# Transformer blocks on one core: the projections ahead of the turned output, one filler matmul less, and the second cross block's context norm made earlier

## Chip, core and metric

The kernel runs on one core of a Trainium2 chip. A core has TensorE (PE, matrix products), VectorE (DVE), ScalarE (ACT), GpSimd (POOL) and SyncE (SP, which issues most transfers here). Each engine runs its own list of instructions in order; they wait for each other through counters. The time is that of one execution on the device in microseconds (us). "Same" and "slower" are judged against the kernel before.

## What is computed

Two transformer blocks one after the other on `x` (16 sequences of 64 tokens of 128 values), with a context `ctx` of the same shape and one condition vector per sequence; 16 heads of 8 values, feed-forward width 512, all in float32. Biases, modulations and gates are left out here where they don't matter:

```python
# block 0
x = x + attn(rope(norm(x) * (1 + g1) + b1), itself) @ sa_out
x = x + attn(rope(norm(x) * (1 + g2) + b2), rope(ctx @ k), ctx @ v) @ ca_out     # the context as it is
x = x + gelu((norm(x) * (1 + g3) + b3) @ w1) @ w2
# block 1
x = x + gate_a * (attn(norm(x) * (1 + sc_a) + sh_a, itself) @ W_proj)
x = x + attn(norm(x) @ W_qc, norm(ctx) @ W_kc, norm(ctx) @ W_vc) @ W_cproj       # the context's own norm
x = x + gate_m * (gelu((norm(x) * (1 + sc_m) + sh_m) @ W_mlp1) @ W_mlp2)
```

`norm` is mean and variance over the 128 values of a token, without weights.

## The kernel before

The work is cut into 48 items: six sub-blocks (SELF0, CROSS0, FFN0, SELF1, CROSS1, FFN1, in that order) by eight pairs of sequences (`PAIRS`). A pair is 128 tokens, so one 128x128 tile. Item g belongs to sub-block g // 8 and pair g % 8. `attention_index` (a in the code) counts the attention items alone; buffers are used in turn by it.

Every engine runs the same outer loop over steps t, and in step t it does the stages of several items: this is a software pipeline written out by hand. For an attention item g the stages are:

- steps g-2 and g-1: statistics on VectorE (`statistics`: `stats`, `mv`, `var`), the power -1/2 on GpSimd (`invert_deviation`: `rstd`), the normalised tile `z` (`normalise` on VectorE, or `scale_and_shift` on ScalarE in SELF0 and CROSS0).
- step g: `turn_input` on TensorE (transpose into `T_ps`), `modulate` on ScalarE (`xnT`).
- step g+1: `project` on TensorE (q and k into `QK_ps`, in SELF0 v into `VY_ps`, else v into `QK_ps`), rotation on VectorE (`turned`, `qkT`) in SELF0 and CROSS0, or `add_qk_bias` on ScalarE in block 1; `place_v` (`VM`).
- step g+2: `spread_q` on GpSimd (`QM`, two instructions of 128x512), `scores` on TensorE into `ST_ps`.
- step g+3: `column_maxima` (`mk`) and `join_maxima` (`mx`) on VectorE, then a small transfer by SyncE (`flat<-mx`).
- step g+4: `take_maxima` on TensorE (subtracts the maxima, from `flat`), `exponentials` on ScalarE (`P`), `weigh_values` on TensorE into `O_ps`.
- step g+5: `invert_sums` (`rden`) and `divide` (`o`) on VectorE, `turn_output` on TensorE (transpose of `o`), `copy_output` (`oT`) on ScalarE, or on VectorE for the last two items of a block.
- step g+6: `block_output` on TensorE into `VY_ps`, `gate_output` (`gy`, only SELF1 and FFN1) and `add_residual` (`x`) on VectorE.

Feed-forward items have `first_product` at g+2, `gelu` and `block_output` at g+5. So a step holds up to eight items, and the order of the calls within a step's body, which is the same for all steps, sets the order on each engine. In TensorE's body `turn_output(t - 5)` stands ahead of `project(t - 1)`; in ScalarE's, `copy_output(t - 5)` ahead of `modulate(t)`. They meet in steps 5 to 16 and 29 to 40. In SELF0 the v part of `project` also waits for the residual sum of the step (`x_ready`), as both use the bank `VY_ps`.

For CROSS1 the context has to be normalised as well. Before, that is done item by item: `sources(g)` returns `[x, ctx]`, and each of statistics, power and normalisation has two instructions instead of one, in steps 30 to 38. The counters then count two norms per item of CROSS1, which is what `norms_before` works out.

At the start, `raise_clock(n)` gives TensorE n products of 128x512 on a constant tile, which no one reads; each is two passes in the trace. It is called with 2 at the very start and with 2 behind the first modulation.

In the profile, L865 is the helper that issues nearly all matmuls, so these are told apart by their tiles; L983 is `take_maxima`, L1012 `turn_output`, L900 `turn_input`.

Of the kernel before, what the change touches and what calls it, by code (L numbers as in the profile page):

```python
# [143 lines left out]
def build(nc, x_d, ctx_d, ctxT_d, condT_d, w_d, lnw_d, wmod_d, vec_d, row_d, const_d, few_d, out_d):  # L144
    with ExitStack() as stack:
# [251 lines left out]
        def _(pool):  # L397
# [27 lines left out]
            def invert_deviation(g):  # L425

                before = norms_before(g)
                if g >= 2:
                    wait(pool, z_ready, norms_before(g - 1))
                for i in range(1 + (kind(g) == CROSS1)):  # L430
                    wait(pool, var_done, before + i + 1)
                    nc.gpsimd.tensor_tensor(rstd[:, g % 2, i:i + 1], var[:, g % 2, i:i + 1], minus_half[:],  # L432
                                            ALU.pow).then_inc(rstd_done, 1)
                if scaled(g):
                    pool.wait_ge(rstd_done, before + 1)
                    nc.gpsimd.tensor_scalar(shift[:, g % 2:g % 2 + 1], mv[:, g % 2, 0, 0:1], rstd[:, g % 2, 0:1], -1.0,
                                            ALU.mult, ALU.mult).then_inc(shift_ready, 1)
# [726 lines left out]
```

## Time and profile before

| | |
|---|---|
| three runs | 192.72 us median (191.49 to 193.91) |
| profiled execution | 192.76 us, span 190.9 us |
| busy in the span | TensorE 172.0, VectorE 151.0, ScalarE 127.2, GpSimd 122.2 us |
| transfers | 7.51 MB, most of them in the first sixth |

The span runs from the first to the last instruction; the rest of the execution's time, 1.9 us, lies around it. Busy times of engines overlap. A line of the timeline is one instruction, or several alike merged (x2, x4); the brackets say how long the engine stood idle before it, and what it then waited for.

### The profile page before, as it was taken

The page shows a single profiled execution, that of the slowest core. Times are in us where ns is not written, and L with a number is a line of the kernel's source. Part 1 is how long each engine was busy: PE and PEld are TensorE (multiplying, and loading weights), DVE is VectorE, ACT ScalarE, POOL GpSimd, SP SyncE. Part 2 cuts the span into 40 slices and gives each one's busy share as a digit, 9 for nine tenths or more (in the row PEclk, how much of TensorE's full clock was granted, in tenths as well). Part 3 has the DMA queues.
Part 4 walks back from the last instruction along what each step waited for, and adds up shares of the span by engine and source line. Part 5 has one row for each costly group of instructions (what it writes and reads, how often), then busy time and mean ns, then how long its engine had stood idle before and what let it go on. Part 6 is the DMA issues. An engine that isn't in the chain of part 4 may idle for free.

```text
span 190.9 us, 8041 instructions
## 1 busy us (share of the span) xinstructions
PE 172.0 (90%) x3040; PEld 120.6 (63%) x3040; DVE 151.0 (79%) x501; ACT 127.2 (67%) x361; POOL 122.2 (64%) x196
## 2 busy tenths in 40 slices
PE   6899968888899989989999898999999999888994
PEld 2466735555556555477997465665666665577994
DVE  5349987888989999979660988999999997968533
ACT  3647865666664565348788867877767777559861
POOL 4429475565867775632545988899888886834720
PEclk9999999999999999999999999999999999999999
DMA  5995000000000000000470000000000000000101
GB/s 147 382 400 152 2 7 7 5 2 7 5 2 9 5 5 5 7 3 5 92 135 0 2 5 5 9 3 7 5 7 5 2 5 10 5 7 0 31 27 55
DMA packets 8605, 7.51 MB, mean 39 GB/s; under 512 B 2900, under 2 KB 7288, under 8 KB 8568
## 3 DMA queue, kind: packets, MB, share of 16 engines
q1 hardware_dynamic: 8096, 6.83, 12.2%
q8 instruction: 24, 0.39, 0.8%
q10 hardware_dynamic: 472, 0.18, 0.5%
q14 instruction: 13, 0.11, 0.2%
HBM read 6.21 MB, written 0.54 MB: 35 GB/s over the span
## 4 chain that ended last, share of the span: by engine, by line
PE 41%; DVE 29%; issue 20%; DMA 5%; ACT 1%; POOL 1%; ACTq 0%; DVEq 0%; POOLq 0%
PE ST_ps L865 12%; PE QK_ps L865 11%; PE O_ps L865 6%; PE VY_ps L865 5%; DVE turned L725 4%; DVE mk L744 4%; DVE stats L694 3%; PE O_ps L1012 3%; DMA flat<-mx 3%; DVE o L776 3%; PE ST_ps L983 3%; DVE rden L767 3%; DVE mv L697 2%; DMA const<-in_const 2%; DVE mx L754 2%
## 5 line engine op out<-in xcount | busy, mean ns | idle before, releaser
L423 POOL TENSOR_TENSOR QM<-qkT,const 128x512 f32<-128x512 f32 x64 | 65.4, 1043 | 34.1 <-DVE qkT L736 16.2
L578 ACT ACTIVATE P<-ST_ps 128x1024 f32<-128x1024 f32 x32 | 32.7, 1023 | 38.3 <-PE ST_ps L983 38.3
L432 POOL TENSOR_TENSOR rstd<-var,minus_half 128x1 f32<-128x1 f32 x56 | 31.0, 558 | 21.9 <-DVE var L700 21.9
L744 DVE TRANSPOSE_TENSOR_REDUCE mk<-ST_ps 128x32 f32<-128x1024 f32 x32 | 40.0, 1249 | 3.0 <-PE ST_ps L865 2.5
L865 PE MATMUL QK_ps<-xnT,w 128*128 128x128 f32 x224 | 32.9, 281 | 0.6 <-ACT hT L599 0.5
L865 PEld LDWEIGHTS QK_ps<-xnT,w 128*128 128x128 f32 x224 | 28.2, 192 | 2.3 <-issue 1.7
L521 ACT ACTIVATE xnT<-T_ps,mod_shift,mod_scale 128x64 f32<-128x64 f32 x72 | 25.3, 409 | 3.3 <-PE T_ps L900 2.3
L865 PE MATMUL ST_ps<-QM,qkT 64*64 64x512 f32 x192 | 26.9, 614 | 0.4 <-ACT P L578 0.3
L865 PEld LDWEIGHTS O_ps<-VM,P 128*32 128x32 f32 x1536 | 15.4, 110 | 18.1 <-issue 17.8
L983 PE MATMUL ST_ps<-flat,negsel 128*128 128x512 f32 x64 | 23.4, 447 | 2.5 <-DMA flat<-mx 2.5
L1012 PE MATMUL O_ps<-const,o 128*128 128x128 f32 x32 | 10.4, 325 | 10.6 <-DVE o L776 9.9
L712 DVE TENSOR_SCALAR z<-x,mv,rstd 128x128 f32<-128x128 f32 x34 | 13.3, 393 | 7.3 <-POOL rstd L432 6.4
L865 PE MATMUL O_ps<-VM,P 128*32 128x18 f32 x1536 | 17.7, 187 | 0.0
L900 PE MATMUL T_ps<-const,z 128*128 128x128 f32 x56 | 14.6, 283 | 0.6 <-DMA const<-in_const 0.6
L1012 PEld LDWEIGHTS O_ps<-const,o 128*128 128x128 f32 x32 | 4.4, 139 | 16.5 <-DVE o L776 16.4
L754 DVE TENSOR_TENSOR mx<-mk 32x32 fp32r<-32x32 f32 x64 | 13.2, 207 | 2.0
L556 ACT ACTIVATE VM<-QK_ps 64x64 f32<-64x64 f32 x64 | 14.2, 222 | 0.6
L725 DVE TENSOR_TENSOR turned<-QK_ps,const 128x512 f32<-128x512 f32 (+1 forms) x16 | 8.9, 554 | 6.8 <-PE QK_ps L865 6.1
L694 DVE BATCH_NORM_STATS2 stats<-x 128x6 f32<-128x128 f32 x48 | 13.6, 283 | 0.3 <-DMA x<-in_x 0.3
L983 PEld LDWEIGHTS ST_ps<-flat,negsel 128*128 128x128 f32 x64 | 9.5, 188 | 4.8 <-DMA flat<-mx 3.8
L865 PE MATMUL VY_ps<-w,oT 128*128 128x128 f32 x64 | 12.4, 275 | 0.0
L900 PEld LDWEIGHTS T_ps<-const,z 128*128 128x128 f32 x56 | 7.9, 141 | 6.4 <-DMA const<-in_const 2.2
(87 smaller groups left out, 298.9 us busy)
## 6 DMA issues: line engine op xcount, KB each, us to landing
w<-in_w SPq DMA_DIRECT2D x2, 512.0 KB, 7.7
gate_rep<-gate_rows SPq DMA_DIRECT2D x2, 512.0 KB, 6.1
ctxT<-in_ctxT SPq DMA_DIRECT2D x1, 512.0 KB, 6.4
w<-in_w SPq DMA_DIRECT2D x2, 256.0 KB, 7.4
ctx<-in_ctx SPq DMA_DIRECT2D x1, 512.0 KB, 9.8
flat<-mx SPq DMA_DIRECT2D x32, 8.0 KB
out_x<-x SPq DMA_DIRECT2D x8, 64.0 KB, 1.5
w<-in_w SPq DMA_DIRECT2D x1, 448.0 KB, 5.6
```

The costliest lines, as they stand in the source:

```text
L423: nc.gpsimd.tensor_tensor(QM[:, a % 3, b], q, hp_mask, ALU.mult).then_inc(qm_ready, 1)
L432: nc.gpsimd.tensor_tensor(rstd[:, g % 2, i:i + 1], var[:, g % 2, i:i + 1], minus_half[:], ALU.pow).then_inc(rstd_done, 1)
L521: i = nc.scalar.activation(xnT[:, g % 3, 0, b], T_ps[:, S * b:S * b + S], ACT.Identity, scale=mod_scale[:, k, 2 * p + b:2 * p + b + 1], bi ...
L578: nc.scalar.activation(P[:, a % 2].rearrange("p b h s -> p (b h s)"), ST_ps[:, 1024 * (a % 2):1024 * (a % 2) + 1024], ACT.Exp, scale=SCALE ...
L694: nc.vector.bn_stats(stats[:, g % 2, i], src[:, p]).then_inc(stats_done, 1)
L725: nc.vector.tensor_tensor(turned[:, r % 2, :, 0:both].rearrange("p n a b s -> p n (a b) s"), QK_ps[:, 0:256 * both].rearrange("p (n a s) - ...
L744: nc.vector.tensor_reduce(mk[:, a % 2], ST_ps[:, 1024 * (a % 2):1024 * (a % 2) + 1024].rearrange("p (j q) -> p q j", q=32), AX.X, ALU.max, ...
L754: nc.vector.tensor_tensor(mx[32 * c:32 * c + 32, a % 2], mk[64 * c:64 * c + 32, a % 2], mk[64 * c + 32:64 * c + 64, a % 2], ALU.max).then_ ...
L865: return nc.tensor.matmul(out, lhsT, rhs, start=first, stop=last)
L900: mm = nc.tensor.transpose(T_ps[:, 128 * i:128 * i + 128], z[:, g % 2, i], ident)
L983: i = nc.tensor.matmul(ST_ps[:, at:at + 512], negsel[:, b], flat[:, a % 2], start=False, stop=True, skip_group_check=True)
L1012: nc.tensor.transpose(O_ps[:, 384:512], o[:, a % 2], ident).then_inc(o_turned, 1)
```

## The change

Four things:

1. TensorE: `project(t - 1)` comes ahead of `turn_output(t - 5)`. The second `raise_clock` has one product instead of two.
2. ScalarE: `modulate(t)` comes ahead of `copy_output(t - 5)`.
3. The context's norm for CROSS1 leaves the items' own norm. All eight pairs have buffers of their own (`ctx_stats`, `ctx_mv`, `ctx_var`, `ctx_rstd`, `ctx_z`). VectorE makes the statistics of pairs 0 and 1 at the end of step 19, of 2 and 3 in step 21, 4 and 5 in step 22, 6 and 7 in step 23, with one `var` for all; GpSimd makes one power of 128x8 in step 24; VectorE normalises four pairs at the end of step 25 and four at the end of step 26.
4. `turn_input` reads the context's half from `ctx_z`, and `norms_before` and `sources` go.

```diff
+CONTEXT_STEP = 19
+CONTEXT_STATISTICS = {CONTEXT_STEP: (0, 2), CONTEXT_STEP + 2: (2, 4), CONTEXT_STEP + 3: (4, 6), CONTEXT_STEP + 4: (6, 8)}
...
+            def invert_context_deviations():
+
+                pool.wait_ge(ctx_var_done, 1)
+                nc.gpsimd.tensor_tensor(ctx_rstd[:], ctx_var[:], minus_half[:].broadcast_to([128, PAIRS]), ALU.pow).then_inc(ctx_rstd_done, 1)
...
+                if t == CONTEXT_STEP + 5:
+                    invert_context_deviations()
...
@@ scalar
+                if valid(t) and not modulated_by_vector(t):
+                    modulate(t)
                 if attn(t - 5) and not copied_by_vector(t - 5):
                     copy_output(t - 5)
-                if valid(t) and not modulated_by_vector(t):
-                    modulate(t)
...
@@ vector
+            def context_statistics(first, last):
+
+                dve.wait_ge(loaded["ctx"], 16)
+                for p in range(first, last):
+                    nc.vector.bn_stats(ctx_stats[:, p], ctx[:, p]).then_inc(ctx_stats_done, 1)
+                for p in range(first, last):
+                    dve.wait_ge(ctx_stats_done, p + 1)
+                    nc.vector.bn_aggr(ctx_mv[:, p], ctx_stats[:, p]).then_inc(ctx_mv_done, 1)
+
+            def context_deviations():
+
+                dve.wait_ge(ctx_mv_done, PAIRS)
+                nc.vector.tensor_scalar(ctx_var[:], ctx_mv[:, :, 1], EPS[1], None, ALU.add).then_inc(ctx_var_done, 1)
+
+            def normalise_context(first, last):
+
+                dve.wait_ge(ctx_rstd_done, 1)
+                for p in range(first, last):
+                    nc.vector.tensor_scalar(ctx_z[:, p], ctx[:, p], ctx_mv[:, p, 0:1], ctx_rstd[:, p:p + 1],
+                                            ALU.subtract, ALU.mult).then_inc(ctx_z_ready, 1)
...
+                if t in CONTEXT_STATISTICS:
+                    context_statistics(*CONTEXT_STATISTICS[t])
+                if t == CONTEXT_STEP + 4:
+                    context_deviations()
+                if t in (CONTEXT_STEP + 6, CONTEXT_STEP + 7):
+                    normalise_context(4 * (t - CONTEXT_STEP - 6), 4 * (t - CONTEXT_STEP - 5))
...
@@ tensor
-                wait(pe, z_ready, norms_before(g) + 1 + (kind(g) == CROSS1))
+                wait(pe, z_ready, g + 1)
 
                 wait(pe, xn_ready, g)
-                n = 1 + (kind(g) == CROSS1)
-                for i in range(n):
-                    mm = nc.tensor.transpose(T_ps[:, 128 * i:128 * i + 128], z[:, g % 2, i], ident)
+                mm = nc.tensor.transpose(T_ps[:, 0:128], z[:, g % 2], ident)
+                if kind(g) == CROSS1:
+                    pe.wait_ge(ctx_z_ready, g % PAIRS + 1)
+                    mm = nc.tensor.transpose(T_ps[:, 128:256], ctx_z[:, g % PAIRS], ident)
                 mm.then_inc(t_done, 1)
...
-                if attn(t - 5):
-                    turn_output(t - 5)
                 if ffn(t - 5):
                     block_output(t - 5)
                 if attn(t - 1):
                     project(t - 1)
+                if attn(t - 5):
+                    turn_output(t - 5)
...
                 if t == -1:
                     modulation(0, 2)
-                    raise_clock(2)
+                    raise_clock(1)
```

TensorE's list in step 6, in SELF0. Before (`O_ps<-const,o` is the turned output, `QK_ps` the projection of q and k, `VY_ps<-w,xnT` its v part, `ST_ps<-QM,qkT` the scores):

```order
L900 MATMUL T_ps<-const,z 128x128 [waits xn_ready,z_ready]
L865 MATMUL VY_ps<-w,oT 128x128 [waits o_ready,v_ready]
L1012 MATMUL O_ps<-const,o 128x128 [waits o_divided]
L865 MATMUL QK_ps<-xnT,w 128x128 [waits roped,xn_ready]
L865 MATMUL QK_ps<-xnT,w 128x128 x3
L865 MATMUL VY_ps<-w,xnT 128x128 [waits x_ready,v_ready]
L865 MATMUL ST_ps<-QM,qkT 64x512 [waits qm_ready,p_ready]
```

After, the same place on TensorE:

```order
L924 MATMUL T_ps<-const,z 128x128 [waits xn_ready,z_ready]
L891 MATMUL VY_ps<-w,oT 128x128 [waits o_ready,v_ready]
L891 MATMUL QK_ps<-xnT,w 128x128 [waits roped,xn_ready]
L891 MATMUL QK_ps<-xnT,w 128x128 x3
L891 MATMUL VY_ps<-w,xnT 128x128 [waits x_ready,v_ready]
L1039 MATMUL O_ps<-const,o 128x128 [waits o_divided]
L891 MATMUL ST_ps<-QM,qkT 64x512 [waits qm_ready,p_ready]
```

The turned output has moved from ahead of the projection to between its v part and the scores; no wait was added or taken away.

VectorE's list from the end of step 26 into step 27, where the maxima of the first item of SELF1 (item 24) are made. Before:

```order
L697 BN_AGGR mv<-stats 128x2 [waits stats_done]
L700 TENSOR_SCALAR var<-mv 128x1 [waits mv_done]
L744 TENSOR_REDUCE mk<-ST_ps 128x32 [waits mx_ready,s_done]
L754 TENSOR_TENSOR mx<-mk 32x32 [waits flat_ready_0,max_done]
L754 TENSOR_TENSOR mx<-mk 32x32
```

After, the same place on VectorE:

```order
L700 BN_AGGR mv<-stats 128x2 [waits stats_done]
L702 TENSOR_SCALAR var<-mv 128x1 [waits mv_done]
L732 TENSOR_SCALAR ctx_z<-ctx,ctx_mv,ctx_rstd 128x128 [waits ctx_rstd_done]
L732 TENSOR_SCALAR ctx_z<-ctx,ctx_mv,ctx_rstd 128x128 x3
L764 TENSOR_REDUCE mk<-ST_ps 128x32 [waits mx_ready,s_done]
L774 TENSOR_TENSOR mx<-mk 32x32 [waits flat_ready_0,max_done]
L774 TENSOR_TENSOR mx<-mk 32x32
```

Four normalisations of the context now stand between the item's own statistics and `mk`.

VectorE's list from the end of step 19 into step 20, ahead of the last turned output of CROSS0. Before:

```order
L694 BN_STATS stats<-x 128x6 [waits z_ready,x_ready]
L697 BN_AGGR mv<-stats 128x2 [waits stats_done]
L700 TENSOR_SCALAR var<-mv 128x1 [waits mv_done]
L767 RECIPROCAL rden<-O_ps 128x16 [waits o_divided,av_done]
L776 TENSOR_TENSOR o<-O_ps,rden 128x128 [waits o_turned,rden_ready]
```

After, the same place on VectorE:

```order
L698 BN_STATS stats<-x 128x6 [waits z_ready,x_ready]
L700 BN_AGGR mv<-stats 128x2 [waits stats_done]
L702 TENSOR_SCALAR var<-mv 128x1 [waits mv_done]
L718 BN_STATS ctx_stats<-ctx 128x6 [waits loaded_ctx]
L718 BN_STATS ctx_stats<-ctx 128x6
L721 BN_AGGR ctx_mv<-ctx_stats 128x2 [waits ctx_stats_done] x2
L787 RECIPROCAL rden<-O_ps 128x16 [waits o_divided,av_done]
L796 TENSOR_TENSOR o<-O_ps,rden 128x128 [waits o_turned,rden_ready]
```

Four instructions of the context's statistics stand ahead of `rden` there.

## Rows read from the trace of the kernel before

**Rows 1.** The page: busy time by engine, and the chain of waits by engine.
```profile
PE 172.0 (90%) x3040; PEld 120.6 (63%) x3040; DVE 151.0 (79%) x501; ACT 127.2 (67%) x361; POOL 122.2 (64%) x196
...
PE 41%; DVE 29%; issue 20%; DMA 5%; ACT 1%; POOL 1%; ACTq 0%; DVEq 0%; POOLq 0%
```
**Rows 2.** Stretches: length, busy time of each engine, granted clock, DMA share, GB/s.
```profile
36.00:40.70 4.70, 4.11 (x92) 2.85 (x88) 3.90 (x12) 3.13 (x10) 2.82 (x4) 1.00 0.03 5
...
60.30:64.20 3.90, 3.48 (x87) 2.20 (x86) 3.52 (x11) 2.29 (x6) 2.84 (x5) 1.00 0.04 8
88.26:100.56 12.30, 12.20 (x100) 11.42 (x101) 8.64 (x39) 9.87 (x36) 5.40 (x12) 1.00 0.45 88
...
130.31:134.40 4.09, 3.91 (x93) 2.58 (x86) 3.96 (x16) 2.99 (x9) 4.01 (x7) 1.00 0.01 2
...
154.98:158.95 3.97, 3.90 (x93) 2.57 (x85) 3.17 (x11) 2.95 (x9) 2.96 (x5) 1.00 0.04 8
```
**Rows 3.** The list of waits: us in total, times, longest.
```profile
DVE turned L725 <- PE QK_ps L865: 6.1, 5, 3.5
```
**Rows 4.** Timeline of the start: start, length (us), engine, line, instruction.
```profile
6.83 3.76 PE L865 MATMUL ST_ps<-warm 128*128 128x512 f32 x4
...
7.50 0.70 ACT L521 ACTIVATE xnT<-T_ps,mod_shift,mod_scale 128x64 f32<-128x64 f32 x2 [0.86 <-DVE mod_shift L634]
...
10.59 1.08 PE L865 MATMUL QK_ps<-xnT,w 128*128 128x128 f32 x8
```
**Rows 5.** Matmuls by tile, 0 to 14 us: duration ns min/median/max, first and last start.
```profile
L865 PE MATMUL ST_ps<-warm x8: 1061/1061/1222, 1.4 to 9.5; 128*128 128x512 f32 x8
...
L865 PE MATMUL ST_ps<-ctxT,w x4: 592/592/595, 11.7 to 13.0; 128*128 128x512 f32 x4
```
**Rows 6.** Timeline of step 7, in SELF0.
```profile
38.50 0.33 PE L1012 MATMUL O_ps<-const,o 128*128 128x128 f32 x1 [0.59 <-DVE o L776]
...
38.90 0.29 DVE L820 TENSOR_TENSOR x<-x,VY_ps 128x128 f32<-128x128 f32 x1
...
39.76 0.69 DVE L725 TENSOR_TENSOR turned<-QK_ps,const 128x512 f32<-128x512 f32 x1 [0.57 <-PE QK_ps L865]
```
**Rows 7.** Timeline of step 12, in CROSS0.
```profile
59.99 0.29 DVE L820 TENSOR_TENSOR x<-x,VY_ps 128x128 f32<-128x128 f32 x1
...
60.40 0.42 DVE L725 TENSOR_TENSOR turned<-QK_ps,const 128x256 f32<-128x256 f32 x1
```
**Rows 8.** Timeline of steps 30 and 31: norms beside GpSimd.
```profile
120.95 0.28 DVE L694 BATCH_NORM_STATS2 stats<-x 128x6 f32<-128x128 f32 x1
...
121.56 0.27 DVE L700 TENSOR_SCALAR var<-mv 128x1 f32<-128x1 f32 x2
...
124.48 0.51 POOL L450 TENSOR_TENSOR gated_bias<-gate_rep,bias_rep 128x128 f32<-128x128 f32 x1
...
124.59 0.48 DVE L712 TENSOR_SCALAR z<-ctx,mv,rstd 128x128 f32<-128x128 f32 x1
```
**Rows 9.** Timeline of step 20, the last turned output of CROSS0.
```profile
87.62 0.26 DVE L767 RECIPROCAL rden<-O_ps 128x16 f32<-128x16 f32 x1
...
88.26 0.33 PE L1012 MATMUL O_ps<-const,o 128*128 128x128 f32 x1 [0.30 <-DVE o L776]
```
**Rows 10.** Timeline of steps 27 and 28, the first item of SELF1.
```profile
105.74 2.04 POOL L423 TENSOR_TENSOR QM<-qkT,const 128x512 f32<-128x512 f32 x2
...
105.86 1.25 DVE L744 TRANSPOSE_TENSOR_REDUCE mk<-ST_ps 128x32 f32<-128x1024 f32 x1
...
107.15 0.89 DVE L754 TENSOR_TENSOR mx<-mk 32x32 fp32r<-32x32 f32 x2
...
110.11 0.73 PE L983 MATMUL ST_ps<-flat,negsel 128*128 128x512 f32 x2 [1.20 <-DMA flat<-mx]
```
**Rows 11.** Timeline of step 33, in CROSS1.
```profile
130.31 0.73 PE L983 MATMUL ST_ps<-flat,negsel 128*128 128x512 f32 x2
...
131.84 0.40 DVE L754 TENSOR_TENSOR mx<-mk 32x32 fp32r<-32x32 f32 x2
```

More of the change, by code:

```diff
@@ L425, in invert_deviation @@
             def invert_deviation(g):
[L427 to L433, printed above, removed]
+                wait(pool, z_ready, g - 1)
+                wait(pool, var_done, g + 1)
+                nc.gpsimd.tensor_tensor(rstd[:, g % 2:g % 2 + 1], var[:, g % 2:g % 2 + 1], minus_half[:],
+                                        ALU.pow).then_inc(rstd_done, 1)
                 if scaled(g):
[L435 to L436 removed]
+                    pool.wait_ge(rstd_done, g + 1)
+                    nc.gpsimd.tensor_scalar(shift[:, g % 2:g % 2 + 1], mv[:, g % 2, 0:1], rstd[:, g % 2:g % 2 + 1], -1.0,
                                             ALU.mult, ALU.mult).then_inc(shift_ready, 1)
+            def invert_context_deviations():
+                pool.wait_ge(ctx_var_done, 1)
+                nc.gpsimd.tensor_tensor(ctx_rstd[:], ctx_var[:], minus_half[:].broadcast_to([128, PAIRS]), ALU.pow).then_inc(ctx_rstd_done, 1)
             def add_bias(g):
@@ L674, in rope_context @@
                                         ALU.add).then_inc(ctx_summed, 1)
-            def sources(g):
-                return [x] + [ctx] * (kind(g) == CROSS1)
             def statistics(g):
-                p, before = g % PAIRS, norms_before(g)
+                p = g % PAIRS
                 if g == 0:
@@ L685, in statistics @@
                     dve.wait_ge(loaded["x"], 16)
-                if g == CROSS1 * PAIRS:
-                    dve.wait_ge(loaded["ctx"], 16)
                 wait(dve, x_ready, g - PAIRS + 1)
-                if g >= 2:
-                    wait(dve, z_ready, norms_before(g - 1))
-                for i, src in enumerate(sources(g)):
-                    nc.vector.bn_stats(stats[:, g % 2, i], src[:, p]).then_inc(stats_done, 1)
-                for i, src in enumerate(sources(g)):
-                    dve.wait_ge(stats_done, before + i + 1)
-                    nc.vector.bn_aggr(mv[:, g % 2, i], stats[:, g % 2, i]).then_inc(mv_done, 1)
@@ L698, in statistics @@
-                for i, src in enumerate(sources(g)):
-                    dve.wait_ge(mv_done, before + i + 1)
-                    nc.vector.tensor_scalar(var[:, g % 2, i:i + 1], mv[:, g % 2, i, 1:2], EPS[LAYER[kind(g)]], None,
-                                            ALU.add).then_inc(var_done, 1)
+                wait(dve, z_ready, g - 1)
+                nc.vector.bn_stats(stats[:, g % 2], x[:, p]).then_inc(stats_done, 1)
+                dve.wait_ge(stats_done, g + 1)
+                nc.vector.bn_aggr(mv[:, g % 2], stats[:, g % 2]).then_inc(mv_done, 1)
```

39 lines of the change are left out of this document (24 added, 15 removed).

## The prediction

> **What bounds the kernel now.** I read the page's first part and the chain of waits first [rows 1]: TensorE is busy for 172.0 us of a span of 190.9, but the chain that ends last is only 41% TensorE; 29% is VectorE. So the bound changes from stage to stage, and I looked at one step of each by stretches of the timeline [rows 2]. In a SELF0 step (4.70 us) TensorE works 4.11 us and VectorE 3.90. In a CROSS0 step (3.90) they work 3.48 and 3.52. From 88.26 to 100.56 us, the feed-forward block, TensorE works 12.20 of 12.30 us: whatever holds it up there is lost. In the first six steps of CROSS1 (130.31 to 134.40) VectorE is at 3.96 and GpSimd at 4.01 of 4.09; once the context norm has run out (154.98 to 158.95) VectorE is at 3.17 of 3.97 and GpSimd at 2.96. The reader is to see that neither engine is full in SELF0: they wait for each other in turn. The chain there reads VectorE `o`, TensorE's turned output, the projection, VectorE `turned`. The list of waits has the price: VectorE waits 6.1 us for projections, in 5 waits, 3.5 of it once at the start [rows 3], so 2.6 us over steps 5 to 8.
>
> **The change, part by part, in order of time.**
>
> *One filler matmul less at the start.* The four passes of the second pair run from 6.83 to about 10.4 us, and the projection of item 0 begins at 10.59, while its operand `xnT` was made from 7.50 to 8.20 [rows 4]. Two of the four passes go, half of about 3.5 us: 1.7 us. But a 512-column pass takes 1061 ns there and 592 ns in the context projection behind it [rows 5]: the first is the pace of the 1.2 GHz level, the second that of 2.4, although the windows show a granted clock of 1.00 all through. The eight records of the projection, 1.08 us at the high level [rows 4], would now run mostly at the low one, 0.9 us more. I take -0.8, between 0 and -1.7. 1.7 needs the rise to come earlier too.
>
> *Projection ahead of the turned output, SELF0.* The projection's operand is a step old, so it no longer waits for `o`. VectorE's idle time ahead of `turned` was 0.57 us per step [rows 6] and 2.6 us in steps 5 to 8. Next late is TensorE itself: the V part of the projection waits for the residual sum `x` (0.29 us from 38.90 [rows 6]), and the turned output and the scores now stand behind it. From there TensorE has some 4.2 us of its own work to the next V, so the step shrinks from 4.7 to about 4.2, not to VectorE's 3.90. With 0.87 us in step 5 and 0.5 in each of the three others: -2.4, between -1.5 and -2.8.
>
> *CROSS0.* No V part and no wait for `x`. `x` ends at 60.28 and `turned` starts at 60.40 [rows 7]: 0.12 us idle, and up to 0.08 more because VectorE starts an instruction that waits for nothing a little ahead of the last one's end. 8 steps by 0.16: -1.3, between -0.8 and -1.6. VectorE remains the bound. The scores can no longer move up far, as they also wait for ScalarE's `P`.
>
> *ScalarE's order.* `xnT` ahead of `oT` costs `oT` up to 0.7 us. In attention steps weigh_values has the scores ahead of it and this is covered. In step 18 only a first product stands between, and weigh_values starts about 0.5 us later; nearly all of that hides behind the wait for the transfer of `flat`. +0.1, at most 0.5.
>
> *Context statistics at the end of steps 19, 21, 22, 23.* Two bn_stats and two bn_aggr take 0.61 us (120.95 to 121.56 [rows 8]). In step 19 they stand right ahead of `rden` of step 20 (87.62), then `o`, then TensorE's turned output at 88.26, which already waited 0.30 us for it [rows 9], and the full TensorE stretch begins there. All of it is lost: +0.6. In steps 21 to 23 VectorE has 3.6 us to spare in the 12.30 of [rows 2], and TensorE waits for results of a step before: 0. GpSimd's power of 128x8 at step 24 has no row; the 128x1 power is a plain single one, so the bound is from one to eight of those; the idle time of GpSimd in that stretch (6.9 of 12.30 us) covers it: 0, at most +0.7 should eight be paid in full.
>
> *Context normalisation, four in step 25, four in step 26.* The first four fall in idle time. The other four stand between `var` and `mk` of item 24, whose maxima, transfer and subtraction are the chain (110.11, after TensorE stood still for 1.20 us [rows 10]). Alone they are 0.25 us each. But the first meets GpSimd's `QM`, which starts at 105.74, before them. [rows 8] show how a tensor_scalar with both operands in SBUF fares beside GpSimd: `z<-ctx` from 124.59 ends at 125.07, 0.08 behind GpSimd's instruction (to 124.99). So the first waits for the first half of `QM`, to 106.8, three more take it to 107.6, and `mk` starts 1.7 us late. Of that, 0.5 is given back: `mx` took 0.89 us there instead of 0.40, because it stood behind the second half of `QM` [rows 10]. +1.3. The low end is 0.5 (no wait at all), the high end 3.7: each normalisation lets the next half of `QM`, then the next bias instruction, go ahead, and `mx` then meets the following `QM`.
> The Trainium skill (SBUF — State Buffer, "Who interferes with whom") says that a VectorE instruction in a two-port mode, tensor_scalar among them, and a GpSimd instruction exclude each other, and "Whoever issues first gets the shared pair for the whole instruction". By a bandwidth view the four would cost 0.5 net, by this rule 1.3 or 3.7; the trace's rows side with the rule, which speaks against this placing.
>
> *Steps 29 to 40.* VectorE, which is full there, loses up to 0.8 us per step in steps 30 to 37 (3.96 against 3.17 where neither context norm nor gate is made [rows 2]), GpSimd loses one power, and the turned output no longer holds the projection. What is late next is a loop that the change leaves alone: subtraction (130.31), output product, gate, `mx` (131.84, 0.40 long) [rows 11], the transfer of `flat`, the next subtraction. That is 1.93 us plus the transfer, and the transfer took 2.07 us where it was waited for (108.04 to 110.11 [rows 10]); 2.16 (132.24 to 134.40) is an upper bound here. So 3.9 to 4.09 against 4.09: for a transfer of 2.0, 0.15 per step by 8 steps, -1.2. In steps 38 to 40 there is no gate; there `mx` cannot start before `QM` is through: 3.8 against 3.97, 3 steps, -0.4. Step 29: -0.2. Together -1.8, between -0.7 and -2.8.
>
> **Sum.** -0.8 -2.4 -1.3 +0.1 +0.6 +1.3 -1.8 = -4.3. The profiled execution took 192.76 us (span 190.9), the median of the runs shown is 192.72, so the sum can be made against either: 188.5 us, 2.2% less. I take differences under 2% as what a measurement of this kernel can't tell from no change.
>
> **Rivals.**
> 1. *The four normalisations alternate with GpSimd's instructions.* For: gated_bias, 0.51 us instead of 0.46, got in between two consecutive normalisations [rows 8]. Against: there GpSimd had asked first. It costs 3.7 instead of 1.3: 190.9 us.
> 2. *The second half doesn't shorten.* The transfer of `flat` takes 2.16 and, with `QM` blocking `mx`, takes the place of VectorE's work. Then only 0.3 of the 1.8 stays: 190.0 us. For: a two-step loop that passes `QM` leads to 3.8 at best. Against: where TensorE waited, the transfer was nearer 2.0.
> 3. *Slower: TensorE reaches its high level late.* What it did before it rose was dense work from 5.85 us on with the filler in it. If 1.7 us less filler puts the rise off, the steps behind run at half pace, and each us of that costs half a us. Without the start the sum is -3.5 and 1.7 comes from the filler, so slower begins when the rise is put off by over 10 us, to some 21 us; at 15 us it would be 195.0. Against: projections and context products follow at once, as dense as the filler.
> The Trainium skill (TensorE: Matmul & The Clock Gate, "What's actually happening") has it that the throttled state is the default and that activity releases it; by that rule the products in the filler's place count as well, and the rise stays where it was.
> 4. *The order frees nothing:* the V part's wait for `x` pins TensorE so that SELF0 keeps its 4.7 us. Then -2.4 is gone: 190.9 us. Against: `x` waits for nothing that now comes later.
>
> **How the numbers follow.** Forecast 0.58; rival 1 0.17; rival 2 0.14; rival 3 0.04 (nearly all of it slower than before); rival 4 0.07. The forecast's own range is 186.4 to 190.0, and of its 0.58 some 0.42 lie under 188.9, the 2% line; the good ends of the others (a small step-26 cost beside rival 2, a large start gain beside 4) give 0.08 more. So faster 0.50, same 0.46, slower 0.04. The range 186.4 to 191.4 takes in rivals 1, 2 and 4 and leaves out rival 3 and the ends where all bounds fall on one side.
>
> **What would show it.** Right: the first rotation of item 0 about 0.8 us earlier; SELF0 steps of 4.2 and CROSS0 steps of 3.7 us; no wait of `turned` for the projection; the turned output of item 15 about 0.6 us later against its step; `mk` of item 24 1.7 us behind `var`; steps 30 to 37 of 3.95. The prediction fails if SELF0 steps stay over 4.5, if 512-column passes are still at 1061 ns after 11 us, if steps 30 to 37 fall to 3.7 (then the transfer is shorter than I take it), or if `mk` of item 24 comes 3 us late.

## The result, and the profile after

The changed kernel takes 194.43 us in the median of 20 executions (192.54 to 197.89), beside 192.7 us (190.97 to 195.19) for the kernel before on the same chip: ratio 1.0075, 95% interval 1.0045 to 1.0106. It is 0.75% slower, which is under the 2% below which the prediction takes a difference for none; the forecast of 188.5 with its range to 191.4 missed. Ratios here compare executions of like state, so they can differ from the quotient of the medians. The profiled execution took 193.49 us, its span 191.7.

The subtraction of the maxima is done once per attention item, so its starts measure the kernel from end to end (us, one profiled execution each; "item 16" and on are counted by `attention_index`, 16 is item 24):

| subtraction of attention item | before | after | after minus before |
|---|---|---|---|
| 1 (step 5) | 26.64 | 24.98 | -1.66 |
| 5 (step 9) | 46.29 | 42.88 | -3.41 |
| 13 (step 17) | 77.53 | 72.40 | -5.13 |
| 15 (step 19) | 84.64 | 79.69 | -4.95 |
| 16 (step 28) | 110.11 | 110.54 | +0.43 |
| 17 (step 29) | 114.14 | 115.94 | +1.80 |
| 18 (step 30) | 118.12 | 119.52 | +1.40 |
| 26 (step 38) | 150.93 | 152.28 | +1.35 |
| 31 (step 43) | 170.31 | 171.02 | +0.71 |

Up to step 19 the change gained 5 us; in steps 19 to 29 it lost 6.75; after that it gained 1.1. The page of the changed kernel (TensorE's busy time; granted clock in 40 slices, in tenths; chain of waits by engine):

```profile
PE 168.3 (88%) x3038; PEld 120.0 (63%) x3038; DVE 154.3 (81%) x494; ACT 125.0 (65%) x361; POOL 119.7 (62%) x189
...
PEclk9999999999999999996999969999999999999999
...
PE 36%; DVE 25%; issue 17%; DMA 16%; ACT 2%; POOL 2%; SPq 1%; DVEq 1%; POOLq 0%; ACTq 0%
```

Beside [rows 1], transfers have gone from 5% of the chain to 16%, and two slices show a clock of 6 tenths. The list of waits (us in total, times, longest) names the transfer; before, the same wait had 2.5 us in 5 times, the longest 1.2. In the changed kernel the subtraction (`take_maxima`) is L1010 and the turned output L1039; in one_in_26 and two_in_26 below the subtraction is L1012.

```profile
PE ST_ps L1010 <- DMA flat<-mx: 10.3, 16, 4.4
```

Stretches of the changed kernel, columns as in [rows 2]: a step of SELF0, one of CROSS0, 86.20 to 89.60, a part of the feed-forward block, the stretch with the wait, the 3.4 us behind it, and two steps of the second half:

```profile
34.34:38.61 4.27, 4.15 (x97) 2.84 (x89) 3.98 (x12) 3.05 (x9) 2.67 (x4) 1.00 0.03 6
53.82:57.46 3.64, 3.42 (x83) 2.17 (x83) 3.41 (x12) 2.17 (x5) 2.80 (x5) 1.00 0.04 9
...
86.20:89.60 3.40, 3.40 (x18) 3.40 (x18) 2.35 (x15) 1.74 (x6) 1.07 (x3) 0.50 0.08 20
90.33:102.60 12.27, 12.00 (x99) 10.54 (x98) 6.82 (x34) 10.75 (x40) 7.55 (x12) 1.00 0.34 64
102.60:110.10 7.50, 3.54 (x25) 2.10 (x23) 7.26 (x16) 3.98 (x12) 6.05 (x9) 1.00 0.01 3
110.10:113.50 3.40, 2.96 (x12) 2.67 (x13) 2.53 (x8) 1.62 (x3) 1.18 (x3) 0.50 0.02 5
131.72:135.81 4.09, 3.64 (x85) 2.43 (x86) 3.89 (x12) 2.88 (x9) 3.77 (x7) 1.00 0.03 6
155.85:159.65 3.80, 3.64 (x94) 2.43 (x86) 3.56 (x11) 3.00 (x10) 3.21 (x5) 1.00 0.02 4
```

The steps of the first half are 4.27 and 3.64 us. The step at 131.72 is as long as in [rows 2] though GpSimd and VectorE have less to do. In two stretches the granted clock is 0.50.

**Step 7**, the counterpart of [rows 6]: the rotation starts 0.06 us after the residual sum's end, waiting for no projection, and the turned output comes after it has started.

```profile
35.99 0.29 DVE L840 TENSOR_TENSOR x<-x,VY_ps 128x128 f32<-128x128 f32 x1
36.34 0.69 DVE L745 TENSOR_TENSOR turned<-QK_ps,const 128x512 f32<-128x512 f32 x1
...
36.72 0.27 PE L1039 MATMUL O_ps<-const,o 128*128 128x128 f32 x1
```

**Steps 19 and 20**, the counterpart of [rows 9]: the statistics stand ahead of `rden`, and the turned output waits 0.90 us instead of 0.30.

```profile
82.66 0.48 DVE L718 BATCH_NORM_STATS2 ctx_stats<-ctx 128x6 f32<-128x128 f32 x2
83.06 0.30 DVE L721 BATCH_NORM_AGGREGATE ctx_mv<-ctx_stats 128x2 f32<-128x6 f32 x2
83.27 0.24 DVE L787 RECIPROCAL rden<-O_ps 128x16 f32<-128x16 f32 x1
...
83.89 0.33 PE L1039 MATMUL O_ps<-const,o 128*128 128x128 f32 x1 [0.90 <-DVE o L796]
```

**Steps 26 to 28**, the counterpart of [rows 10], and under it the normalisations that run between 103.5 and 104.5 us and between 104.5 and 105 (count: shortest/median/longest in ns, first and last start):

```profile
102.96 2.04 POOL L431 TENSOR_TENSOR QM<-qkT,const 128x512 f32<-128x512 f32 x2
...
103.07 2.53 DVE L732 TENSOR_SCALAR ctx_z<-ctx,ctx_mv,ctx_rstd 128x128 f32<-128x128 f32 x4
...
105.52 1.24 DVE L764 TRANSPOSE_TENSOR_REDUCE mk<-ST_ps 128x32 f32<-128x1024 f32 x1
...
106.43 2.04 POOL L431 TENSOR_TENSOR QM<-qkT,const 128x512 f32<-128x512 f32 x2
106.79 1.72 DVE L774 TENSOR_TENSOR mx<-mk 32x32 fp32r<-32x32 f32 x2
...
110.54 1.22 PE L1010 MATMUL ST_ps<-flat,negsel 128*128 128x512 f32 x2 [4.40 <-DMA flat<-mx]
```
```profile
L732 DVE TENSOR_SCALAR ctx_z<-ctx,ctx_mv,ctx_rstd x2: 1018/1048/1079, 103.1 to 104.0; 128x128 f32<-128x128 f32 x2
...
L732 DVE TENSOR_SCALAR ctx_z<-ctx,ctx_mv,ctx_rstd x1: 1079/1079/1079, 104.0 to 104.0; 128x128 f32<-128x128 f32 x1
```

The reader is to see two normalisations of 1.02 and 1.08 us, each about as long as the half of `QM` beside it. The other two take 0.34 us each. The two halves of `QM` run on undelayed, 2.04 us as before. `mk` starts at 105.52 instead of 103.07, where the normalisations start; it is 2.45 us late, and so `mx` comes beside the next `QM` and takes 1.72 us instead of 0.89. The subtraction waits 4.40 us instead of 1.20, and is done at half clock (1.22 us instead of 0.73).

**Step 33**, the counterpart of [rows 11]: GpSimd makes one power instead of two, so `gated_bias` now runs beside `mx`, which takes 0.60 instead of 0.40 us.

```profile
132.83 0.55 POOL L437 TENSOR_TENSOR rstd<-var,minus_half 128x1 f32<-128x1 f32 x1
133.35 0.46 POOL L460 TENSOR_TENSOR gated_bias<-gate_rep,bias_rep 128x128 f32<-128x128 f32 x1
```
```profile
133.25 0.60 DVE L774 TENSOR_TENSOR mx<-mk 32x32 fp32r<-32x32 f32 x2
...
135.81 0.73 PE L1010 MATMUL ST_ps<-flat,negsel 128*128 128x512 f32 x2 [0.45 <-DMA flat<-mx]
```

### The profile page after: what moved, and what is told of

Same layout as the page of the kernel before. It is cut to its first block, busy times and chain, and to the rows that moved or that the text cites. A ratio compares the mean times of both kernels' runs of the same rounds, so it can differ in the third digit from the quotient of the medians.

```text
span 191.7 us, 8023 instructions
## 1 busy us (share of the span) xinstructions
PE 168.3 (88%) x3038; PEld 120.0 (63%) x3038; DVE 154.3 (81%) x494; ACT 125.0 (65%) x361; POOL 119.7 (62%) x189
## 4 chain that ended last, share of the span: by engine, by line
PE 36%; DVE 25%; issue 17%; DMA 16%; ACT 2%; POOL 2%; SPq 1%; DVEq 1%; POOLq 0%; ACTq 0%
DMA flat<-mx 12%; PE ST_ps L891 9%; PE ST_ps L1010 7%; PE VY_ps L891 7%; PE O_ps L891 6%; PE QK_ps L891 6%; DVE mx L774 5%; DMA ctxT<-in_ctxT 3%; DVE mk L764 3%; DVE turned L745 3%; DVE stats L698 2%; PE T_ps L924 2%; DVE rden L787 2%; DVE mv L700 2%; DVE x L840 1%
## 5 line engine op out<-in xcount | busy, mean ns | idle before, releaser
L437 POOL TENSOR_TENSOR rstd<-var,minus_half 128x1 f32<-128x1 f32 x48 | 26.4, 551 | 24.0 <-DVE var L702 24.0
L1010 PE MATMUL ST_ps<-flat,negsel 128*128 128x512 f32 x64 | 23.9, 455 | 10.7 <-DMA flat<-mx 10.3
L891 PE MATMUL QK_ps<-xnT,w 128*128 128x128 f32 x224 | 32.4, 279 | 0.5 <-ACT hT L611 0.5
L1010 PEld LDWEIGHTS ST_ps<-flat,negsel 128*128 128x128 f32 x64 | 9.7, 192 | 14.0 <-DMA flat<-mx 13.2
L774 DVE TENSOR_TENSOR mx<-mk 32x32 fp32r<-32x32 f32 x64 | 16.0, 250 | 2.0
L711 DVE TENSOR_SCALAR z<-x,mv,rstd 128x128 f32<-128x128 f32 x34 | 12.8, 376 | 5.5 <-POOL rstd L437 5.2
L924 PE MATMUL T_ps<-const,z 128*128 128x128 f32 x48 | 13.7, 285 | 1.3 <-DMA const<-in_const 0.8
L611 ACT ACTIVATE hT<-QK_ps,vec 128x128 f32<-128x128 f32 x32 | 9.1, 368 | 3.7 <-PE QK_ps L891 3.6
L1039 PE MATMUL O_ps<-const,o 128*128 128x128 f32 x32 | 9.3, 291 | 2.5 <-DVE o L796 2.4
L611 ACT ACTIVATE hT<-ST_ps,vec 128x128 f32<-128x128 f32 x32 | 9.2, 376 | 3.5 <-PE ST_ps L891 3.5
L552 ACT ACTIVATE qkT<-QK_ps,vec 128x128 f32<-128x128 f32 x32 | 10.1, 373 | 2.0 <-PE QK_ps L891 2.0
```

The lines of the kernel that those rows point to most:

```text
L437: nc.gpsimd.tensor_tensor(rstd[:, g % 2:g % 2 + 1], var[:, g % 2:g % 2 + 1], minus_half[:], ALU.pow).then_inc(rstd_done, 1)
L611: i = nc.scalar.activation(hT[:, n % 4, c], h_ps[:, 128 * c:128 * c + 128], func, bias=vec[:, at + c:at + c + 1])
L774: nc.vector.tensor_tensor(mx[32 * c:32 * c + 32, a % 2], mk[64 * c:64 * c + 32, a % 2], mk[64 * c + 32:64 * c + 64, a % 2], ALU.max).then_ ...
L891: return nc.tensor.matmul(out, lhsT, rhs, start=first, stop=last)
L924: mm = nc.tensor.transpose(T_ps[:, 0:128], z[:, g % 2], ident)
L1010: i = nc.tensor.matmul(ST_ps[:, at:at + 512], negsel[:, b], flat[:, a % 2], start=False, stop=True, skip_group_check=True)
```

## The experiments

Ratios are to the kernel before on the same chip, with 95% intervals. "The wait" is that of the subtraction of item 24 for its maxima.

### Each part alone

```diff
@@ order_only: before, tensor and scalar
-                if attn(t - 5):
-                    turn_output(t - 5)
                 if ffn(t - 5):
                     block_output(t - 5)
                 if attn(t - 1):
                     project(t - 1)
+                if attn(t - 5):
+                    turn_output(t - 5)
...
@@ filler_only: before
-                    raise_clock(2)
+                    raise_clock(1)
...
@@ context_only: after, with both of these lines and orders as before
```

> The kernel before with only the new order on TensorE (projection ahead of the turned output) and ScalarE. Theory A (the order gains as predicted up to step 17, all that is lost comes from the context norm's places at the ends of steps 19 and 26): the turned output of item 15 is 3.4 us earlier than before without the start's gain; that gain is kept to the end, and the steps of CROSS1 stay at about 4.1 us since the loop over the maxima's transfer sets them; median 3.2 to 3.8 us under the kernel before, ratio 0.981 to 0.984. Rival B (the order itself is what makes the second half lose, or brings stretches of a lower granted clock): ratio 0.995 or above, with a granted clock under 1.00 after 80 us. Rival C (VectorE is what holds steps 30 to 37): nothing is different from A here.

> The kernel before with only the one filler product less at the start. Predicted -0.8 us (0 to -1.7), ratio 0.996. Rival: less filler makes the granted clock fall back more often later or rise later, then 1.00 or above and a clock under 1.00 somewhere.

> The changed kernel with the old orders on TensorE and ScalarE and both filler products: only the context's norm is moved. Theory A: 0.7 us lost at step 19, some 3.2 us at step 26 and up to 1.5 us twice from a lower granted clock behind these two places, with nothing gained in steps 30 to 37: +3.5 to +6 us, ratio 1.018 to 1.031. Rival C (VectorE's work holds steps 30 to 37, and the new orders are what keep those steps long): steps 30 to 37 fall from 4.1 to under 3.9 us and the ratio is under 1.01.

| | median, us | ratio |
|---|---|---|
| order_only | 189.81 | 0.9871 (0.9822 to 0.992) |
| filler_only | 191.85 | 0.9987 (0.9955 to 1.0019) |
| context_only | 198.88 | 1.0213 (1.0132 to 1.0294) |

The new order is worth 2.5 us (1.5 to 3.4 by the interval), under the 3.2 to 3.8 expected. From the first subtraction to that of step 19 it gains 3.34 us (58.66 instead of 62.00), and the way on to item 24 is as before (25.49, 25.47). But from step 29 to 43 it takes 57.08 us instead of 56.17, so theory A was wrong there. Between its subtractions of steps 33 to 36 lie 4.65, 4.82 and 4.66 us. The timeline of order_only shows a reason for the second, from 130.36 to 135.18:

```profile
128.95 2.04 POOL L423 TENSOR_TENSOR QM<-qkT,const 128x512 f32<-128x512 f32 x2
129.00 1.08 DVE L712 TENSOR_SCALAR z<-ctx,mv,rstd 128x128 f32<-128x128 f32 x1
...
130.36 0.72 PE L983 MATMUL ST_ps<-flat,negsel 128*128 128x512 f32 x2 [0.72 <-DMA flat<-mx]
```
```profile
132.75 0.40 DVE L754 TENSOR_TENSOR mx<-mk 32x32 fp32r<-32x32 f32 x2
...
135.18 0.73 PE L983 MATMUL ST_ps<-flat,negsel 128*128 128x512 f32 x2 [0.59 <-DMA flat<-mx]
```

The context's normalisation, still made item by item, comes right behind `QM`'s start and takes 1.08 us, as long as `QM`'s first half, instead of 0.33 to 0.48 in the kernel before. `mx` follows 2.39 us after the subtraction instead of 1.53 in [rows 11]. This is one meeting of eight: two others take 0.61 us, the rest 0.33 to 0.34. The 4.65 us ahead of it have an `mx` of 0.73 us that starts 1.91 us after the subtraction, and the 4.66 behind it a transfer of 2.73 us (137.11 to 139.84); why these two are long stays open.

One filler product less is worth 0.25 us, with 0.8 inside the interval and zero too. context_only loses 4 us: its wait is 4.43 us, and the stretch behind it is at half clock:

```profile
114.37 1.22 PE L1010 MATMUL ST_ps<-flat,negsel 128*128 128x512 f32 x2 [4.43 <-DMA flat<-mx]
```
```profile
114.30:117.70 3.40, 3.33 (x13) 3.03 (x14) 2.12 (x8) 1.61 (x3) 0.77 (x2) 0.50 0.04 10
```

In that execution the mean clock of the 3.4 us after these is 0.67, and the next subtraction comes 6.61 us later instead of 4.03. From step 29 to 43 it is 0.54 us faster than before. That is hardly more than single traces differ by: filler_only, whose edit touches the start alone, takes 56.66 us there instead of 56.17.

### The normalisations in step 26

```diff
@@ norms_early: after
-                if t in (CONTEXT_STEP + 6, CONTEXT_STEP + 7):
-                    normalise_context(4 * (t - CONTEXT_STEP - 6), 4 * (t - CONTEXT_STEP - 5))
+                if t == CONTEXT_STEP + 6:
+                    normalise_context(0, PAIRS)
...
@@ one_in_26 (two_in_26 with 2 for 1): after
+                if t == CONTEXT_STEP + 6:
+                    normalise_context(0, PAIRS - 1)
+                if t == CONTEXT_STEP + 7:
+                    normalise_context(PAIRS - 1, PAIRS)
```

> The changed kernel with all eight normalisations of the context at the end of step 25 and none at the end of step 26. Theory A: the subtraction of item 24 no longer waits 4.4 us for its maxima but some 1.2 to 1.5, and the low-clock stretch behind it goes: 3 to 5 us under the changed kernel, ratio to before 0.980 to 0.993. Rival D (the wait has another cause, such as the transfer itself or the order of ScalarE): the wait stays over 3 us and the ratio stays at 1.00 or above.

> The changed kernel with seven normalisations of the context in step 25 and one in step 26. Theory H (alternation: each of the first two normalisations in step 26 lets a half of QM go ahead and waits for it): one delays mk of item 24 by 1.0 us, and the subtraction of item 24 by some 0.5, as mx then no longer stands behind QM (0.4 to 0.6 us instead of 0.89). Ratio 0.980. Theory I, the forecast's (only the first waits): the same here.

> Six normalisations in step 25 and two in step 26. Theory H: mk is 2.0 us late, and mx then meets the first half of the next QM: the subtraction of item 24 comes 2.0 to 2.5 us later than with none in step 26. Ratio 0.988 to 0.991, or higher where the wait of more than 3 us brings the granted clock down. Theory I: mk is 1.3 us late and the subtraction 0.8: ratio 0.982.

| in step 26 | the wait, us | to the next subtraction | ratio |
|---|---|---|---|
| 0 (norms_early) | 1.16 | 4.02 | 0.9775 (0.9727 to 0.9822) |
| 1 | 1.85 | 4.02 | 0.9844 (0.9776 to 0.9911) |
| 2 | 3.42 | 5.61 | 0.9961 (0.9925 to 0.9998) |
| 4 (the changed kernel) | 4.40 | 5.40 | 1.0075 (1.0045 to 1.0106) |

Where these four instructions stand is worth 3% of the kernel, from 1.0075 to 0.9775. That is more than expected of norms_early (0.980 to 0.993), as its trace lacks both stretches at half clock. The ladder tells theories H and I apart: by I, the forecast's, two normalisations cost 0.8 us; they cost 2.26 in the wait alone. The timelines of norms_early, of one_in_26 (its normalisation alone) and of two_in_26:

```profile
102.28 1.25 DVE L764 TRANSPOSE_TENSOR_REDUCE mk<-ST_ps 128x32 f32<-128x1024 f32 x1
...
103.57 0.89 DVE L774 TENSOR_TENSOR mx<-mk 32x32 fp32r<-32x32 f32 x2
...
106.49 0.73 PE L1010 MATMUL ST_ps<-flat,negsel 128*128 128x512 f32 x2 [1.16 <-DMA flat<-mx]
```
```profile
102.51 1.01 DVE L732 TENSOR_SCALAR ctx_z<-ctx,ctx_mv,ctx_rstd 128x128 f32<-128x128 f32 x1
```
```profile
102.13 2.02 DVE L732 TENSOR_SCALAR ctx_z<-ctx,ctx_mv,ctx_rstd 128x128 f32<-128x128 f32 x2
...
104.07 1.24 DVE L764 TRANSPOSE_TENSOR_REDUCE mk<-ST_ps 128x32 f32<-128x1024 f32 x1
...
105.34 1.24 DVE L774 TENSOR_TENSOR mx<-mk 32x32 fp32r<-32x32 f32 x2
...
108.61 0.79 PE L1012 MATMUL ST_ps<-flat,negsel 128*128 128x512 f32 x2 [3.42 <-DMA flat<-mx]
```

Two normalisations take 2.02 us, both halves of `QM`; one takes 1.01. The ratio of two_in_26 is above the expected 0.991, and the clock falls behind the wait there too (0.51 from 109.2 to 112.6 us, the next subtraction 5.61 us later), the case that the expectation left open. The timed executions show the same ladder in their mean granted clock: it is 1.000 in five of six with none in step 26, in two of six with one, in none of 12 with two and in none of 20 with four.

### The clock behind the wait

```diff
@@ filled_wait: after, tensor, ahead of the step's take_maxima
+                if t == SELF1 * PAIRS + 4:
+                    wait(pe, xn_ready, t)
+                    for _ in range(6):
+                        matmul(T_ps[:, 256:512], warm[:, 0:128], warm[:, 0:256])
```

> The changed kernel with six products of 128x256 on the constant tile (some 3.5 us of TensorE work that no one reads) in TensorE's list ahead of the subtraction of item 24, where TensorE otherwise stands still for 4.4 us. Theory E (the granted clock falls to half because TensorE stood still there): the stretch at half clock behind it goes, the distance from this subtraction to the next is 4.0 us instead of 5.4, the best mean granted clock of a run is 1.00 instead of 0.991, and the ratio to before is 1.000 instead of 1.0075. Rival F (the fall has another cause, such as the load of the whole stretch): the clock still falls there and the ratio stays at 1.007 or goes up by what the filler delays.

192.33 us, ratio 0.9983 (0.9944 to 1.0023): 0.9% less than the changed kernel, by adding work to it. Maxima and transfer are as late as in the changed kernel, but TensorE stands still for only 1.64 us ahead of the subtraction, the subtraction takes 0.73 us, and the next one follows after 4.02 instead of 5.40 us:

```profile
105.34 2.86 PE L891 MATMUL T_ps<-warm 128*128 128x256 f32 x12
...
106.07 1.72 DVE L774 TENSOR_TENSOR mx<-mk 32x32 fp32r<-32x32 f32 x2
...
109.84 0.73 PE L1010 MATMUL ST_ps<-flat,negsel 128*128 128x512 f32 x2 [1.64 <-DMA flat<-mx]
```

In 9 of its 12 timed executions the mean granted clock is 1.000; in the 20 of the changed kernel it is never above 0.991. Theory E holds, and rival F, by which the clock would still fall, is out.

### Statistics, and the loop over the maxima

```diff
@@ both: norms_early, and
-CONTEXT_STATISTICS = {CONTEXT_STEP: (0, 2), CONTEXT_STEP + 2: (2, 4), CONTEXT_STEP + 3: (4, 6), CONTEXT_STEP + 4: (6, 8)}
+CONTEXT_STATISTICS = {CONTEXT_STEP + 2: (0, 3), CONTEXT_STEP + 3: (3, 6), CONTEXT_STEP + 4: (6, 8)}
...
@@ both_mx_first: both, vector (order_mx_first: the same on order_only)
+                if attn(t - 3):
+                    join_maxima(t - 3)
                 if valid(t - 6) and kind(t - 6) in (SELF1, FFN1):
                     gate_output(t - 6)
-                if attn(t - 3):
-                    join_maxima(t - 3)
...
@@ power_kept: both, gpsimd
+                if kind(g) == CROSS1:
+                    nc.gpsimd.tensor_tensor(spare[:, g % PAIRS:g % PAIRS + 1], ctx_var[:, g % PAIRS:g % PAIRS + 1], minus_half[:], ALU.pow)
...
@@ context_moved_well: both, with the old orders and both fillers
```

> The changed kernel with all eight normalisations of the context in step 25 and the first statistics in step 21 instead of 19 (three pairs each in steps 21 and 22, two in step 23). Theory A: the distance from the subtraction of item 15 to that of item 24 is 25.5 us as before instead of 26.1, 0.6 us less than with the normalisations alone moved (ratio 0.9775), so 0.974. Rival: the statistics in steps 21 and 22 delay the feed-forward block's norms or GpSimd's powers, and the 0.6 us is not gained.

> The same with the joining of the maxima ahead of the gate on VectorE. Theory G (steps 30 to 37 are set by the loop subtraction, output product, gate, mx, transfer, subtraction): with mx ahead of the gate the loop is cut, the waits of the subtraction for its transfer (0.2 to 0.8 us in each) go, and the steps fall from 4.1 to 3.7 or 3.8: 2.4 to 3.2 us less than without it, ratio 0.958 to 0.962. Rival C (VectorE's or GpSimd's work sets them): they stay at 4.0 or above, ratio 0.97 or above.

> The kernel before with the new orders on TensorE and ScalarE and mx ahead of the gate; the context's norm is made item by item as before. With the orders alone steps 30 to 37 were 4.3 us in the mean, with waits of 0.3 to 1.0 us for the transfer. Theory G: these waits go and VectorE's own work, some 3.95 us, sets the step: 2.5 us less than with the orders alone (ratio 0.987), so 0.974. Rival C: no gain, 0.987.

> The version with normalisations and statistics both moved, plus one power of 128x1 on GpSimd for each item of CROSS1, into a tile that no one reads: it stands where the kernel before has the context's power. Theory J (the steps 31 to 37 stay near 4.1 us because GpSimd, freed of the power, makes gated_bias while VectorE makes mx, which takes 0.60 instead of 0.40 us): mx is back at 0.40 us there and the steps are at 3.9 us, 1.0 to 1.5 us less in all, in spite of more work: ratio 0.966 to 0.969 after 0.974. Rival K (GpSimd's own work is what sets these steps): they get longer, by up to 0.5 us each, ratio 0.98 or above.

> The kernel before with only the context's norm moved, normalisations in step 25 and statistics from step 21 on; old orders on TensorE and ScalarE, both filler products. Theory A: nothing is lost at steps 19 and 26; in steps 29 to 42 0.5 us is gained, as between the traces of the kernel before and of the one with the context's norm alone. Ratio 0.997. Rival L (the context's move is worth by itself what it is worth beside the new orders, 1.9 us of these steps): 0.990.

| | median, us | item 15 to 24 | steps 30 to 37, each | step 29 to 43 | ratio |
|---|---|---|---|---|---|
| before | 192.7 | 25.47 | 4.10 | 56.17 | |
| the change | 194.43 | 30.85 | 4.10 | 55.08 | 1.0075 |
| both | 187.38 | 25.45 | 4.10 | 55.08 | 0.9737 (0.9694 to 0.9779) |
| both_mx_first | 185.66 | 25.44 | 3.91 | 53.53 | 0.9645 (0.9596 to 0.9695) |
| power_kept | 187.38 | 25.49 | 4.00 | 54.47 | 0.9756 (0.9699 to 0.9812) |
| order_mx_first | 190.6 | 25.46 | 4.40 | 57.53 | 0.9863 (0.9791 to 0.9934) |
| context_moved_well | 192.21 | 25.49 | 4.08 | 55.71 | 0.9975 (0.9935 to 1.0015) |

- *both:* the statistics, moved from step 19 to steps 21 to 23, give back 0.67 us beside norms_early (26.12 to 25.45 in the traces), as expected. This is the change as described, with two places put right: 2.6% faster than before.
- *both_mx_first:* the loop holds these steps in part once the context's norm is out of them (3.91 us a step instead of 4.10). With `mx` ahead of the gate, `mx` at 134.23 leads to a subtraction at 136.63 with no wait, and 1.7 us go. Less than the 2.4 to 3.2 expected: steps 31 to 34 still have waits of up to 0.89 us. It is the fastest version, 3.6% under the kernel before.

```profile
134.23 0.40 DVE L774 TENSOR_TENSOR mx<-mk 32x32 fp32r<-32x32 f32 x2
...
136.63 0.73 PE L1010 MATMUL ST_ps<-flat,negsel 128*128 128x512 f32 x2
```

- *order_mx_first:* a miss of theory G. Here the context's norm is still item by item, `z<-ctx` still takes up to 1.08 us beside `QM`, and cutting the loop brings nothing (0.9863 after 0.9871). That `z<-ctx` is the reason is likely and not shown: it takes 1.07 or 1.08 us in two of the eight steps only, which are followed by the longest, 5.54 and 4.84 us.
- *power_kept:* `mx` is at 0.39 to 0.42 us again in seven of the eight steps, and the trace from step 29 to 43 is 0.6 us shorter with eight more GpSimd instructions. Rival K is out. But the 1.0 to 1.5 us expected aren't there, and the ratio can't be told from that of both. The collision is shown by the trace; its price there is a few tenths of a us, near what single traces differ by.

```profile
131.11 0.42 DVE L777 TENSOR_TENSOR mx<-mk 32x32 fp32r<-32x32 f32 x2
131.23 0.55 POOL L438 TENSOR_TENSOR rstd<-var,minus_half 128x1 f32<-128x1 f32 x1
```

- *context_moved_well:* the context's move is worth about 0.5 us by itself, with zero inside the interval, order 2.5, filler 0.25: 3.2 us. Together, in both, they are 5.1 us. The traces show where the rest is: order_only needs 57.08 us from step 29 to 43, both 55.08. The meeting of `z<-ctx` with `QM`, which the move takes away, is one part of these 2 us (some 0.9 in its step); the others were not taken apart.

## Why the prediction was wrong

**The step that failed** is the term of +1.3 for the four normalisations in step 26. What happened was rival 1, held at 0.17: they alternate with GpSimd's instructions. The forecast let only the first wait, then the others run through, and `mx` be 0.5 us shorter. In the trace the second waits for the second half of `QM` (`mk` 2.45 us late instead of 1.7), and `mx` meets the next `QM` (1.72 us, 0.83 longer than before). Measured is +3.2 (4.40 less 1.20), near rival 1's 3.7; it is less because after two halves `QM` was through and the last two normalisations ran free. Of the 1.9 us missed, about 0.75 is the second wait and the rest is `mx`.
The Trainium skill (SBUF — State Buffer, "Who interferes with whom") has the lock held for a whole instruction by whoever issues first. By that rule, and the trace agrees (1.02 us instead of 0.34), a normalisation that finds GpSimd at work waits for its instruction.
What the forecast left out is in the trace: behind the first normalisation it is GpSimd's second half of `QM` that goes ahead, and the second normalisation takes 1.08 us.

**The mechanism that was missing** is the clock in mid-kernel, a term that the sum put at nothing. It was weighed for the start alone (rival 3). Behind the wait of 4.4 us TensorE is granted 0.50 for 3.4 us, and the next step is 1.37 us longer; filled_wait takes that away. A second such stretch lies at 86.2 to 89.6 us and costs 1.6 us: from the turned output at 83.89 to the transposition at 90.33 it takes 6.44 us, and 4.81 both before (88.26 to 93.07) and in norms_early. So of the 5.38 us lost between items 15 and 24, 0.6 is the statistics, 3.2 the wait, and 1.6 this stretch, whose cause stays open (below). The normalisations alone, 1.9 us over their term, would have left the forecast at 190.4, inside its range; the 1.37 us of clock behind the wait take it out (191.8), and the stretch at 86.2 further.
The Trainium skill (TensorE: Matmul & The Clock Gate, "HAM oscillation — how this bites in real kernels") tells of a kernel whose array was throttled again after each wait for a transfer; the wait of 4.40 us for `flat` ahead of 110.54, with 0.50 granted behind it, is such a case.

By the terms of the sum:

- *Filler, -0.8:* between -0.9 and +0.4 by filler_only, middle -0.25. By single traces it can't be sized: the first subtraction lies at 21.02 to 22.03 us with one filler product and at 21.46 to 23.09 with two, so the first rotation, 2.7 us earlier in the trace after (9.06 for 11.78), isn't evidence for the term. The two passes that are left took 1.10 us in the changed kernel's trace and 2.06 in filler_only's, which has the same list there, so part of the 1.66 us that the start gained in this pair of traces is luck. The 0.9 us that the forecast set against the gain didn't show either: the projection behind the filler took 1.30 us in filler_only instead of 1.08. Rival 3 is out: at 12.8 us the projection of eight records takes 1.06 us, the high level's pace.
- *SELF0, -2.4:* -1.75 (steps 5 to 8), inside the bounds. Steps 7 and 8 came to 4.27, as forecast; 5 and 6 stayed at 4.87 and 4.49: at the end of step 5 the subtraction waits 0.40 us for its transfer, and in step 6 the V part waits 0.34 us for `x`. Rival 4 is out.
- *CROSS0, -1.3:* -1.72, just over its bound of -1.6, with steps of 3.60 to 3.73 and the last of 3.94. Together the two are -3.5 for -3.7, right.
- *ScalarE's order, +0.1:* +0.18 from step 17 to 19.
- *Statistics in step 19, +0.6:* right, 0.60 in the wait of the turned output, 0.67 when moved. Steps 21 to 23 and the power: the feed-forward stretch from 90.33 to 102.60 took 12.27 us, its counterpart before (93.07 to 105.39, other bounds than in [rows 2]) 12.32: nothing, right.
- *Steps 29 to 40, -1.8:* -1.54, and -1.09 up to step 43. That is inside the bounds by luck: steps 30 to 37, which were to bring 1.2 of it, brought 0.05, while step 29 brought 0.40 instead of 0.2 and steps 38 to 40 brought 1.09 instead of 0.4. The transfer was sized right (2.0; 1.94 to 2.03 in most of the waits). What failed is the 0.40 us for `mx`: it became 0.60 in most of these steps, since GpSimd with one power less reached `gated_bias` earlier. power_kept, with `mx` back at 0.40, has steps of 4.00 us instead of the 3.95 forecast, so this accounts for about 0.10 of the 0.15 us a step. Rival 2's outcome, no shorter steps, held for these eight.

The forecast had -4.3. With -1.66 at the start, -1.75, -1.72, +0.18, +5.38, +1.37 and -1.09 the traces sum to +0.71; of its difference to the forecast, 1.9 us are the normalisations and 3.0 the two stretches at half clock (1.6 and 1.37); the other terms, off by up to 0.9 us each, nearly cancel.

## What to carry to other kernels

Before putting VectorE work like these normalisations, from SBUF to SBUF, ahead of an instruction on the chain, look at which GpSimd instructions are in line there, and count one of them for each VectorE instruction until they run out, as one took 1.01 us here, two 2.02 and four 2.53; one step earlier, here in idle time, the same work was free. Look then at what the delayed instruction will meet: `mx` ran into the next `QM`. Then ask how long TensorE will stand still for the result, since waits of 3.42 us and more were paid again here in granted clock behind them. And a part whose traces differ by 0.5 us alone can be worth 2 beside another that moves the engines against each other (57.08 to 55.08), so parts are judged together too.

## What was unexpected of the hardware

- The fall of the clock follows single waits in mid-kernel: after 3.42, 4.40 and 4.43 us of standing still TensorE was granted the low level in each of three traces, and after 1.2 us (before, both) it stayed at 1.00 in every one. It also stayed at 1.00 behind waits of 1.64 and 1.85 us in the traces of filled_wait and one_in_26, but of one_in_26's six timed executions four have a mean under 1.00 (0.991 or 0.973), so these runs don't say from which wait on the clock is safe.
- The fall at 86.2 us stays open. Ahead of it TensorE had waited 0.47 us at 79.03 and 0.90 us at 83.89, but filled_wait has the same two waits there (0.46 and 0.91), norms_early the second (0.90), and both traces stayed at 1.00. With the statistics moved, all six timed executions of both kept 1.000; but with the statistics where the change has them, five of six of norms_early and nine of 12 of filled_wait did too. So nothing here shows that the statistics cause it, and it isn't in every execution.
- Where `QM` had started first, as in these meetings, it was not slowed: it took 2.04 us beside one, two and four normalisations, while VectorE paid in full. Elsewhere GpSimd pays too: `gated_bias` takes 0.51 us instead of 0.46 in [rows 8].
